# Moved work at the chunk ends of a selective scan and at the entry of an expert stage, with two result loads cut in halves

### What does this kernel compute?

```python
def mixer(x, ...):                         # 8 sequences of 256, width 128
    xz = layernorm(x) @ W_in.T
    x_part, z = split(xz)                  # 256 channels each
    xc = silu(causal_conv(x_part))
    dt = softplus(xc @ W_dt.T + b_dt)
    Bm, Cm = xc @ W_B.T, xc @ W_C.T        # 16 states
    h[t] = h[t-1] * exp(A * dt[t]) + xc[t] * Bm[t] * dt[t]    # per channel and state
    y[t] = sum_n(h[t] * Cm[t]) + xc[t] * D
    return x + (y * silu(z)) @ W_out.T

def ffn(x, ...):                           # 2048 tokens
    logits = relu(x @ Wr1 + br1) @ Wr2 + br2
    tg, ti = top_k(softmax(logits), 2);  tg = softmax(tg / 2)
    out = silu(x @ Ws1 + bs1) @ Ws2 + bs2
    for e in range(8):
        w = sum(tg * (ti == e))
        out += w * (silu(x @ We1[e] + be1[e]) @ We2[e] + be2[e])
    return out

x = x + mixer(layernorm(x)); x = x + ffn(layernorm(x))
x = x + attention(layernorm(x)); x = x + ffn(layernorm(x))
```

### What does the change do?

At the end of a chunk, the two gating instructions go between recurrences of the next chunk's first group, where they stood behind the whole group; GpSimd's multiplication by silu(z) goes to the second and third group, the projection is cut in two parts in the third and fourth, and the residual goes to the fifth. Some step sizes move on GpSimd. In the first group, the second half of the turned inputs gets a bank of its own, and `scaled(0)` goes ahead of one decay. The last multiplication by C goes from GpSimd to VectorE, and the last gating ahead of the closing of the layer norm. In an expert stage, 8 of the 32 one-hot matrices go from VectorE to ScalarE, and half of the shared layer's third chunk goes behind the row numbers on TensorE. The first and the last of the four result loads become two each.

```diff
                xpad_f[:, 0:NI * CW].rearrange("p (i t) -> p i t", i=NI)]
+        apart_b = ybuf[:, 1, :].bitcast(BF16).rearrange("p (s n j) -> p s n j", s=2, n=4)
         trow = sb("trow", [P, NQ], U32)
...
         m2_dt, m2_dx = (sem("m2_" + q) for q in ("dt", "dx"))
+        m3_hd = sem("m3_hd")
         m3_a, m3_bb, m3_cb, m3_cs, m3_b, m3_sc, m3_hc, m3_ns, m3_ya, m3_y, m3_o, m3_x = (
...
         FS = {q: sem(f"f_{q}") for q in (
-            "st", "sv", "tr", "xt", "r1", "r1s", "lg", "g", "ge", "ga", "mk", "pf", "nx", "lo", "ic", "tr_i", "eb", "rm", "xw",
+            "st", "sv", "tr", "xt", "r1", "r1s", "lg", "g", "ge", "ga", "mk", "pf", "nx", "lo", "la", "ab", "ic", "tr_i", "eb", "rm", "xw",
             "l1", "h", "l2", "x", "bt", "bx", "wc", "b1", "bh", "b2", "by", "zy", "so", "dn",
-            *(f"ld{u}" for u in range(UB)), *(f"yl{c}" for c in range(NCH)))}
-
-
-        RUN = dict(st=NCH, tr=NCH, xt=NCH, r1=1, r1s=1, lg=1, g=2 * NT + 38, ge=3, ga=3, mk=1, pf=2, nx=4, lo=4, ic=1,
+            *(f"ld{u}" for u in range(UB)), *(f"yl{c}" for c in range(NCH)), "yh0", f"yh{NCH - 1}")}
+
+
+        RUN = dict(st=NCH, tr=NCH, xt=NCH, r1=1, r1s=1, lg=1, g=2 * NT + 38, ge=3, ga=3, mk=1, pf=2, nx=4, lo=4, la=2, ab=2, ic=1,
                    tr_i=1, eb=1, rm=1, xw=32 * NCH, l1=NCH * NI, h=NCH * NI, l2=NCH, x=NCH, yl=16, bt=NQ,
                    bx=NQ, wc=NB, b1=NB, bh=NB, b2=NB, by=2 * NB, zy=1, so=16 * NQ, dn=2 * NT)
+
+        def turned_bank(c, half):
+            return bank[3 if (c, half) == (0, 1) else 7]
...
             a.wait_ge(f["nx"], 2 + k * RUN["nx"])
+            for r in range(2):
+                for n in range(4):
+                    at = 16 * r + 12 + n
+                    last = nc.scalar.activation(apart_b[:, r, n, :], lanes[:], ACT.Abs, scale=-1.0, bias=lane[:, at:at + 1])
+                last.then_inc(f["ab"], 1)
             nc.scalar.activation(inb_id[:, :, 0, :], inb, ACT.Copy, scale=p32[:, 0:1]).then_inc(f["nx"], 1)
+            for r in range(2):
+                a.wait_ge(f["ab"], r + 1 + k * RUN["ab"])
+                nc.scalar.activation(lane1[:, 16 * r + 12:16 * r + 16, :], apart_b[:, r, :, :], ACT.Relu, scale=-1.0,
+                                     bias=one_t[:, 0:1]).then_inc(f["la"], 1)
             for b in range(NI):
...
             for c in range(NCH):
-                sp.dma_start(yin[:, :, c * CT:(c + 1) * CT, :], yv[:, :, c * CT:(c + 1) * CT, :]).then_inc(f[f"yl{c}"], 16)
+                if c in (0, NCH - 1):
+                    for q in range(2):
+                        sp.dma_start(yin[:, q, c * CT:(c + 1) * CT, :], yv[:, q, c * CT:(c + 1) * CT, :])\
+                            .then_inc(f[f"y{'lh'[q]}{c}"], 16)
+                else:
+                    sp.dma_start(yin[:, :, c * CT:(c + 1) * CT, :], yv[:, :, c * CT:(c + 1) * CT, :]).then_inc(f[f"yl{c}"], 16)
...
             for n in range(2 * NT):
-                last = nc.vector.tensor_scalar(lane1[:, n, :], lanes_b[:], lane[:, n:n + 1], None, ALU.is_equal)
+                if n % 16 < 12:
+                    last = nc.vector.tensor_scalar(lane1[:, n, :], lanes_b[:], lane[:, n:n + 1], None, ALU.is_equal)
                 if n % 8 == 7:
...
             v.wait_ge(f["x"], c + 1 + k * RUN["x"])
-            v.wait_ge(f[f"yl{c}"], (k + 1) * RUN["yl"])
+            v.wait_ge(f[f"y{'lh'[q if c in (0, NCH - 1) else 0]}{c}"], (k + 1) * RUN["yl"])
             for n in range(c * CT, (c + 1) * CT):
...
                 pe.wait_ge(f["lo"], r + 1 + k * RUN["lo"])
+                if r % 2:
+                    pe.wait_ge(f["la"], r // 2 + 1 + k * RUN["la"])
                 for n in range(8 * r, 8 * r + 8):
...
-            shared1(2)
+            shared1(2, (0, 1))
             for r in range(4):
                 slots(r)
+            shared1(2, (2, 3))
             shared2(2)
...
+            def gated(c, h):
+                pool.wait_ge(m3_ya, 2 * c + h + 1 + 2)
+                nc.gpsimd.tensor_tensor(ybuf[:, h, :], ybuf[:, h, :], zs[:, h, cols(c)], ALU.mult).then_inc(m3_y, 1)
+
             for h in range(2):
...
                 if c == 1 and m in (1, 3):
-                    step_input(c, m // 2)
-                if 1 < c < NCH and m in (1, 2):
-                    step_size(c, m - 1)
+                    step_input(1, m // 2)
+                if c == 1 and m in (5, 7):
+                    step_size(2, m // 6)
+                if c > 1 and m in (1, 2):
+                    gated(c - 2, m - 1)
                 if 1 < c < NCH and m in (3, 4):
                     step_input(c, m - 3)
+                if c == 2 and m == 6:
+                    step_size(3, 0)
+                if c == 3 and m == 0:
+                    step_size(3, 1)
                 for u in range(4):
...
                     pool.wait_ge(m3_sc, k + 1 + NR)
-                    nc.gpsimd.tensor_tensor(hst[:, u, :], hst[:, u, :], Csb[:, i % 2, :], ALU.mult).then_inc(m3_hc, 1)
-
-                if g and g % NP == 0:
-                    c = g // NP - 1
-                    for h in range(2):
-                        pool.wait_ge(m3_ya, 2 * c + h + 1 + 2)
-                        nc.gpsimd.tensor_tensor(ybuf[:, h, :], ybuf[:, h, :], zs[:, h, cols(c)], ALU.mult)\
-                            .then_inc(m3_y, 1)
+                    if k < 4 * NG2 - 1:
+                        nc.gpsimd.tensor_tensor(hst[:, u, :], hst[:, u, :], Csb[:, i % 2, :], ALU.mult).then_inc(m3_hc, 1)
...
                 nc.scalar.activation(dtxT[:, c % 2, 2 * half:2 * half + 2, :],
-                                     bank[7][:].rearrange("p (n e) -> p n e", n=2), ACT.Copy).then_inc(m3_de, 1)
+                                     turned_bank(c, half)[:].rearrange("p (n e) -> p n e", n=2), ACT.Copy).then_inc(m3_de, 1)
...
             dtx_out(0, 1)
+            scaled(0)
             decays(0, 2)
-            scaled(0)
             decays(0, 3)
...
-            def gate_y(c):
-
-                for h in range(2):
+            def gate_y(c, hs=range(2)):
+
+                for h in hs:
                     v.wait_ge(m3_ns, (c + 1) * 2 * NS - 1 + h + NR)
...
                 scan(g, 1)
+                if c and m == 0:
+                    gate_y(c - 1, (0,))
                 scan(g, 2)
+                if c and m == 0:
+                    gate_y(c - 1, (1,))
                 if g + 1 < NG2:
...
                     inputs(g + 1, 1)
-                if c and m == 0:
-                    gate_y(c - 1)
-                if c and m == 1:
+                if c and m == 4:
                     residual(c - 1)
+            v.wait_ge(m3_cs, 2 * NG2 + 2)
+            v.wait_ge(m3_sc, 4 * NG2 + NR)
+            nc.vector.tensor_tensor(hst[:, 3, :], hst[:, 3, :], Csb[:, 1, :], ALU.mult).then_inc(m3_hd, 1)
             v.wait_ge(m3_x, NCH - 1)
...
                 ln_moments(v, "lnf0", c)
+            gate_y(NCH - 1)
             ln_close(v, ln_set("lnf0", 0))
-            gate_y(NCH - 1)
             residual(NCH - 1)
...
                         pe.wait_ge(m3_x, c - 1)
-                pe.wait_ge(m3_de, 2 * c + half)
+                if c:
+                    pe.wait_ge(m3_de, 2 * c + half)
                 for n in range(2):
...
                         at = c * CW + (2 * half + n) * P
-                        last = nc.tensor.transpose(bank[7][:, (2 * n + h) * P:(2 * n + h + 1) * P],
+                        last = nc.tensor.transpose(turned_bank(c, half)[:, (2 * n + h) * P:(2 * n + h + 1) * P],
                                                    dtx[:, h, at:at + P], ident[:])
...
                     pe.wait_ge(m3_ya, 2 * c + h + 1)
-                pe.wait_ge(m3_hc, k + 1 + 4)
+                if k == 4 * NG2 - 1:
+                    pe.wait_ge(m3_hd, 1)
+                else:
+                    pe.wait_ge(m3_hc, k + 1 + 4)
                 nc.tensor.matmul(bank[4 + h][:], ident[:], hst[:, u, :], start=(m == 0 and u < 2),
...
-            def project_y(c):
+            def project_y(c, ns=range(CT)):
                 pe.wait_ge(m3_y, 2 * c + 2)
-                for n in range(CT):
+                for n in ns:
                     for h in range(2):
...
                                                 wboT[:, 2 + h, :], start=(h == 0), stop=(h == 1))
-                last.then_inc(m3_o, 1)
+                if ns[-1] == CT - 1:
+                    last.then_inc(m3_o, 1)
...
                 sum_state(g, 1)
-                if c and m == 0:
-                    project_y(c - 1)
+                if c and m in (2, 3):
+                    project_y(c - 1, (2 * m - 4, 2 * m - 3))
                 if c < NCH - 1 and m in (5, 6):
```

### What does the profiler show before the change?

How to read it: one execution, slowest core, us unless ns; L and a number is a source line. 1 busy time by engine, 2 the same in 40 slices (tenths; PEclk the granted TensorE clock), 3 DMA queues, 4 the chain that set the end, 5 groups by cost and what they waited for, 6 DMA issues and landing times.

```text
span 754.9 us, 14361 instructions
## 1 busy us (share of the span) xinstructions
PE 658.2 (87%) x4480; PEld 462.8 (61%) x4493; DVE 540.1 (72%) x1289; ACT 484.1 (64%) x1219; POOL 397.4 (53%) x390
## 2 busy tenths in 40 slices
PE   4897997997897977989995799999999959899991
PEld 2346444444354434789995466666666646798991
DVE  5784998997997993855555668777777855754555
ACT  5678896896895865347764346766666645367660
POOL 4915898898996882177773121122221001577760
PEclk9996898999998997999998579999999989999996
DMA  7800000000000003011113000000000003011115
GB/s 171 259 1 0 1 1 1 0 1 1 1 0 2 1 0 112 1 50 54 50 51 117 21 0 2 1 2 2 1 1 2 1 2 112 25 54 48 54 44 174
DMA packets 24851, 26.85 MB, mean 36 GB/s; under 512 B 5605, under 2 KB 17434, under 8 KB 24778
## 3 DMA queue, kind: packets, MB, share of 16 engines
q1 hardware_dynamic: 20458, 17.29, 7.5%
q0 software_dynamic: 4320, 8.64, 3.9%
HBM read 16.48 MB, written 9.44 MB: 34 GB/s over the span
## 4 chain that ended last, share of the span: by engine, by line
PE 51%; DVE 12%; DMA 2%; issue 2%; ACT 2%; POOL 1%; DVEq 0%; POOLq 0%
PE banks L763 10%; PE banks L772 9%; PE banks L1103 7%; PE banks L1136 3%; PE banks L1832 3%; PE banks L1117 3%; PE banks L1108 3%; PE banks L693 2%; PE banks L702 2%; DVE X L667 2%; DMA arena<-results 1%; PE banks L1124 1%; DVE conv L1625 1%; PE banks L1062 1%; DVE st_six L281 1%
## 5 line engine op out<-in xcount | busy, mean ns | idle before, releaser
L1323 POOL TENSOR_TENSOR conv<-conv,bcr 128x512 f32<-128x512 f32 x128 | 160.2, 1273 | 29.8 <-DVE conv L1625 28.5
L1625 DVE TENSOR_TENSOR_SCAN conv<-decay,banks 128x512 f32<-128x512 f32 x128 | 149.3, 1202 | 17.9 <-PE banks L1832 9.1
L1832 PE MATMUL banks<-conv,ident 128*128 128x512 f32 x256 | 141.9, 637 | 16.0 <-DVE xnT L1632 11.0
L863 ACT ACTIVATE arena<-banks,ngm 128x128 f32<-128x128 f32 (+1 forms) x256 | 86.6, 422 | 72.2 <-DVE ngm L933 72.2
L422 ACT ACTIVATE conv<-banks,arena 128x128 f32<-128x128 f32 x240 | 68.5, 368 | 36.7 <-PE banks L763 35.9
L1033 POOL TENSOR_SCALAR arena<-arena,own 128x256 f32<-128x256 f32 x28 | 25.3, 920 | 114.5 <-ACT arena L889 114.5
L1449 ACT ACTIVATE decay<-arena,Am 128x510 f32<-128x510 f32 x128 | 84.9, 713 | 0.3 <-DVE Am L1648 0.3
L772 PE MATMUL banks<-we,conv 128*128 (+1 forms) x624 | 82.9, 276 | 0.7 <-ACT conv L422 0.7
L457 POOL DMA_INDIRECT arena<-rows_x,trow x64 | 63.4, 991 | 33.2 <-issue 15.5
L463 POOL DMA_INDIRECT results<-arena,trow x64 | 65.3, 1020 | 24.6 <-issue 14.4
L772 PEld LDWEIGHTS banks<-we,conv 128*128 128x128 f32 x624 | 76.3, 193 | 1.1 <-ACT conv L422 1.1
(11 more groups left out here) (255 smaller groups left out, 1257.2 us busy)
## 6 DMA issues: line engine op xcount, KB each, us to landing
rows_x<-D SPq DMA_DIRECT2D x16, 256.0 KB, 2.3
arena<-results SPq DMA_DIRECT2D x8, 512.0 KB, 6.6
we<-in_L_ffn_We SPq DMA_DIRECT2D x1, 2048.0 KB
we<-in_L_ffn_We SPq DMA_DIRECT2D x8, 256.0 KB
X<-in_L_attn_a_x SPq DMA_DIRECT2D x4, 256.0 KB, 3.9
arena<-rows_x,trow POOLq DMA_INDIRECT x64, 2.6
results<-arena,trow POOLq DMA_INDIRECT x64
out<-X SPq DMA_DIRECT2D x4, 256.0 KB, 2.3
```

The source lines that it names most:

```text
L863: last = nc.scalar.activation(PR[:, t % 2, j, at:at + kw], score_bank(t, j)[:, at:at + kw], ACT.Exp, bias=ngm[:, t % 2, h, qt, w:w + 1])
L1323: nc.gpsimd.tensor_tensor(hst[:, u, :], hst[:, u, :], Csb[:, i % 2, :], ALU.mult).then_inc(m3_hc, 1)
L1625: nc.vector.tensor_tensor_scan(hst[:, u, :], decay[:, u, :, :].rearrange("p b t -> p (b t)"), src[:], 0.0, ALU.mult, ALU.add).then_inc(m3_ ...
L1832: nc.tensor.matmul(bank[4 + h][:], ident[:], hst[:, u, :], start=(m == 0 and u < 2), stop=(m == NP - 1 and u >= 2)).then_inc(m3_ns, 1)
```

### How fast was the old version?

| what | us |
|---|---|
| median of 3 executions | 753.09 (753.02 to 754.56) |
| profiled execution, its own time | 756.69 |
| its span | 754.9 |
| VectorE busy | 540.1 (72%) |
| TensorE busy (matmul) | 658.2 (87%) |
| ScalarE busy | 484.1 (64%) |
| GpSimd busy | 397.4 (53%) |
| the recurrences, L1625, 128 of them | 149.3, 1202 ns each |
| multiplication by C, L1323, 128 of them | 160.2, 1273 ns each |
| VectorE waits for the first result load, second expert stage | 4.40 |

### What happened to the run time?

The edit saved 2.9% of the run time.

The kernel after takes 730.18 us (median, 727.95 to 734.27) where the kernel before takes 752.7 us; the ratio is 0.9711, with a 95% interval from 0.9683 to 0.9739, or 19.6 to 23.9 us less. The forecast was 734 us in a range from 729 to 739.

The account below looks back on a forecast made before the run. VectorE was taken to bound the scan, with no idle time in mid-chunk (5.64 us a group). The terms 16 - 2 + 1.4 + 1.2 + 1.4 + 1 gave 19 us less, or 734 us; 8 times in 10 between 729 and 739.

Parts of the forecast that it names:

- the chunk ends give about 16 us: Scan's three chunk ends: with gating between recurrences and the projection later, 5.8 and 4.7 us less; about 16 us together.
- the cause named: Chunk-end waits: banks 4 and 5 come free late, then TensorE's projection waits for GpSimd with the next sums behind it.
- 2 us are given back in the groups behind: Groups after a chunk end: half projections on TensorE in two, an extra GpSimd multiplication in four; 2 us taken back.
- the first group wins 1.4 us: Scan's start: of the 3.97 us wait for the turned inputs, the change was given 1.4 us.
- the scan's end wins 1.2 us: Scan's end: one multiplication on GpSimd (1.27 us by the page) saved, about 1.2 us.
- each expert entry wins 0.7 us: Expert entry, two stages: a quarter of 6.99 us leaves VectorE; counted as 0.7 us in each.
- The forecast's doubt: Expert entry: TensorE, doing the shared layer's rest after the row numbers, may become the later of the two engines.
- the halved loads win 0.5 us in each stage: Result loads: halves start the additions earlier, an estimated 0.5 us of the 4.40 us wait, twice.

Follow-up runs that it names:

- The later work moved alone: Kernel before, gating left in place; only GpSimd's silu(z) multiplication, projection halves, residual and step sizes moved as in the change: 744.78 us, ratio 0.9882.

### Why was the prediction right on the time, and where its sum was off?

The main cause of the 2.9% is that at the three chunk ends of the scan VectorE no longer waits. Before, the distance between the first input products of two groups was 12.63, 11.69 and 12.87 us there, against 5.64 us inside a chunk; after, it is 6.94, 6.96 and 6.93 us. That is 16.4 us, of which 5.0 us are given back in groups behind. Put alone into the kernel before, the rearranged ends shorten the scan from 207.4 to 195.1 us and the kernel by 12.0 us (8.3 to 15.6), more than half of the 21.8 us that the ratio gives for the whole change (the interval reaches from 38 to 72% of it). Of the rest only the expert entry was tried alone. A part of the waits was TensorE's clock, which fell to half behind TensorE's own wait at a chunk end: over the scan the mean granted clock is 0.93 before and 0.98 after.

Step by step:

- That the chunk ends give about 16 us because a group and the gating cost 5.64 and 1.40 us: right, 16.4 us. Of the cause named, one half holds: banks 4 and 5 came free late, and TensorE stood 3.66 us for the gating. The other half, that TensorE then stands at the projection for GpSimd, does not hold in the kernel before: GpSimd's multiplication had ended 1.0 to 1.4 us earlier at every end, and what stood ahead of the next sums was the projection's own 2.0 to 2.7 us, in part at half clock. That stand appears only when the gating is moved alone: TensorE then stood 4.44 us at the projection, the projection took 3.7 to 3.8 us, VectorE waited 6.2 to 6.5 us for the sums behind it, and the kernel became slower (755.2 against 752.5 us). The later work moved alone shortened the scan by 3.8 us, with the gating still ahead of the first sums. Together it was 12.3 us, so most of the gain comes only with the pair.
- That 2 us are given back in the groups behind: the term that was mis-sized. It was 5.0 us. At the first two ends GpSimd has a fifth multiplication in four groups in a row (at the third in two), 6.14 us of work per group at a pace of 5.64 us, and in two groups TensorE has half a projection. With GpSimd's multiplication by silu(z) nearly left out, 1.7 of the 5.0 us remain, with the projection nearly left out 3.0 us. Both engines were named in the forecast, but their delays were not added up over the groups.
- That the first group wins 1.4 us: it won about 1.8. The third recurrence starts 4.53 instead of 6.29 us after the first, and the whole scan is 1.8 us shorter in the kernel after (193.25 us) than in the one with only the rearranged ends (195.07 us).
- That the scan's end wins 1.2 us, by one multiplication less on GpSimd: the size was near, 0.85 us from the end of the last recurrence to the last residual (11.42 to 10.57 us), but the reason was wrong. Before, the last gating did not wait for its sums; it stood behind the layer norm's moments and closing. One instruction of that closing took 1.45 us beside a large GpSimd addition, and 0.17 us after, when the addition was over (1.45 or 1.46 us in all five profiles with the old order, 0.17 us in all three with the new). The multiplication that VectorE took over costs it 0.97 us there. That the end would be better without it is only argued; it wasn't tried.
- That each expert entry wins 0.7 us: too small. The new entry alone took 4.4 us from the kernel (2.4 to 6.4). The row numbers come 1.7 us sooner, since TensorE reaches its part with half of the shared layer's chunk (1.7 us) still to do later and VectorE's own part is 1.3 us shorter; these two were not tried apart. The forecast's doubt, that TensorE then becomes the later one, shows as well: the first expert matmul comes 6.89 instead of 6.17 us behind the row numbers. What was not foreseen is that the attention stage behind it is some 2 to 4.6 us shorter in the profiles, where its stretch at half clock ends sooner.
- That the halved loads win 0.5 us in each stage: more in the first, and not settled in the second. In the first stage the additions begin 3.07 instead of 4.74 us after the load's start. In the second, where all chunks are added in a row, they begin 2.3 us sooner after the last scatter and then wait, so that the last addition ends 16.1 us after that scatter, against 16.2 us before. Over all profiles it ends 16.2 to 16.9 us after it in the five with whole loads and 15.1 to 16.1 us in the three with halves, so the second stage wins between nothing and 1.8 us.

These are TensorE's rows at the second chunk end of the kernel before, the sums, which waited for the gating, and the projection, which started without a wait:

```profile
178.68 2.08 PE L1832 MATMUL banks<-conv,ident 128*128 128x512 f32 x2 [3.66 <-DVE xnT L1632]
...
182.28 1.95 PE L1839 MATMUL banks<-wboT,xnT 128*128 128x128 f32 x16
```

These are the second stage's additions, VectorE's rows of before and then of after:

```profile
743.57 8.59 DVE L667 SCALAR_TENSOR_TENSOR X<-arena,wk,X 128x128 f32<-128x128 f32 x32 [4.40 <-DMA arena<-results]
```

```profile
715.43 2.36 DVE L687 SCALAR_TENSOR_TENSOR X<-arena,wk,X 128x128 f32<-128x128 f32 x8 [2.15 <-DMA arena<-results]
...
719.79 6.39 DVE L687 SCALAR_TENSOR_TENSOR X<-arena,wk,X 128x128 f32<-128x128 f32 x24 [2.00 <-DMA arena<-results]
```

One wait of 4.40 us became two, of 2.15 and 2.00 us: the second chunk's load is issued behind both halves of the first. In these two profiles the end of the stage moves by 0.1 us.

So the time came out 4 us below the forecast and inside its range, because the size of the chunk ends was read rightly, while the loss behind them (3 us too small) and the gain of the entries (about 3 us too small) were both off and nearly cancelled, which is luck.

On the 1.45 us instruction: the Trainium skill, page "SBUF — State Buffer", section "Who interferes with whom", says that a VectorE instruction with two inputs from SBUF contends with a GpSimd instruction that reads SBUF. The traces agree; here are GpSimd's and VectorE's rows of before and then of after:

```profile
279.11 2.35 POOL L1339 TENSOR_TENSOR we<-we,bs 128x1024 f32<-128x1024 f32 x1
...
280.04 1.45 DVE L310 SCALAR_TENSOR_TENSOR st_b<-st_mv,st_r 128x12 f32<-128x12 f32 x1
```

```profile
263.56 2.34 POOL L1366 TENSOR_TENSOR we<-we,bs 128x1024 f32<-128x1024 f32 x1
...
268.38 0.17 DVE L311 SCALAR_TENSOR_TENSOR st_b<-st_mv,st_r 128x12 f32<-128x12 f32 x1
```

Before, it ended at 281.49, 0.03 us after GpSimd's addition (281.46); after, GpSimd stood idle beside it.

### What carries over to other kernels?

Where several engines work in a ring, a boundary often hides two waits one behind the other: list what stands in each in-order queue between the freed buffer and the next instruction that needs it, and move all of it, since moving one alone (the gating here) can cost time (2.7 us). Look at the clock behind such a wait too: here the work that followed it ran at half clock, and that went with the wait. Work that is moved into a saturated loop is not free on an engine whose own pace is only a little faster than the loop's: add its excess per group over all groups in a row (here 0.5 us in each of up to four). Whether spreading the extra pieces would let it catch up was not tried. When the first load is cut in halves, the next load is issued later, so judge such a cut by the end of the stage: the first addition came 2.3 us sooner here, the last one 0.1 us.

### What did the runs show of the hardware that was not expected?

After the wait for the results, in which TensorE stood 8.3 to 10.0 us, it runs at half its full clock (1.2 GHz, granted 0.50) far into the attention stage, though it is busy again: in the kernel with only the rearranged chunk ends the mean over the third ten microseconds from the first added result is still 0.57, with TensorE busy for all of them. With the new expert entry the clock was back sooner, 0.67 over the five microseconds from 20 to 25 us, and 1.00 over the next five. All four profiles with the old entry are still at 0.50 from 20 to 25 us after the first added result, and all four with the new one lie at 0.57 to 0.67 there and at 1.00 over the next five; why the entry, 90 us ahead, has to do with it stays open.

TensorE's clock also fell in the stalls at the chunk ends. With the gating moved alone it was granted 0.50 from 179 to 185 us, behind a stand of 4.44 us, and the sixteen projection matmuls took 3.78 us. In the kernel before, two sums behind a stand of 3.66 us took 2.08 us, with 0.61 granted from 178 to 180 us and 0.53 over the next two, where two sums took 1.02 us at 1.00. In the kernel after, the clock is 1.00 around all three ends, and eight projection matmuls take 1.05 us.
